# Reordering two PE steps in a group loop, and moving a network's bias from TensorE to VectorE, in a one-core MetaFormer layer

### What is the reference?

```python
# x: (64, 14, 14, 512); D1 = 1024, 8 heads
def gtu2d(x):                      # called on _ln_c(x)
    u = silu(x @ Wu + bu)
    v = silu(x @ Wv + bv)
    r = pos @ rpe_pos_w + rpe_pos_b                # pos: 27 x 27 = 729 relative positions
    for w, b in ((rpe_w1, rpe_b1), (rpe_w2, rpe_b2), (rpe_w3, rpe_b3)):
        r = relu(simple_rms_norm(r)) @ w + b       # 512 x 512 each
    r = relu(simple_rms_norm(r)) @ rpe_out_w + rpe_out_b
    a = r * GAMMA ** dist                          # the convolution's kernel, by channel
    y = fft_convolve(v, a)                         # 14 x 14 positions, by channel
    return u * y @ Wo + bo
def ffn(x):                        # called on _ln_t(t); t: (64, 196, 512)
    ll, lh, hl, hh = haar_dwt2(x)                  # pairs of tokens x pairs of channels
    h = gelu(interp_linear_last(ll, 512) @ fc1_w.T + fc1_b)
    return haar_idwt2(h @ fc2_w.T + fc2_b, lh, hl, hh)
x = x + gtu2d(_ln_c(x))
t = tokens(x); t = t + ffn(_ln_t(t))
```

### What was edited?

It has two parts. In the group loop, the turning of the sums (`make_ll`) now stands after the use of z of block 5 and no longer ahead of it. In the network, the bias matmuls are gone: VectorE reads each product from PSUM, adds bias times `R` (now on all 128 partitions) and writes `pre` to SBUF; ScalarE takes relu (high part alone) and square from `pre`, and VectorE takes the low part as max(pre, 0) - high, in two halves. Layer 0, which has no such bias, is read from PSUM by both engines, and the plain relu is no longer written there either. The biases come in one load, with a layout by partition made on the host.

```diff
@@ rel_mlp, PE
-                        pe.wait_ge(relu_ready, 2 * (use - 2))
+                        pe.wait_ge(lo_ready, use - 2)
                         pe.wait_ge(squared, use - 2)
...
-                                nc.tensor.matmul(banks[6 + i][0:1, 0:HW], ones[:, 0:1], half(T, i),
+                                nc.tensor.matmul(banks[6 + i][:, 0:HW], ones[:], half(T, i),
                                                  start=True, stop=True).then_inc(summed, 1)
-                    if l:
-
-                        if m == 0:
-                            pe.wait_ge(bias_loaded, 16 * (L - 1))
-                            pe.wait_ge(rooted, 2 * l)
-                        for n in range(2):
-                            nc.tensor.matmul(out[n], bias[:, l - 1, c], half(R, n), start=False, stop=True).then_inc(prod, 1)
@@ rel_mlp, ACT
-                    if use >= 2:
-                        act.wait_ge(lo_ready, use - 1)
-                    act.wait_ge(prod, 2 * use + 2)
                     bank = [banks[2 * (use % 3) + n][:, 0:HW] for n in range(2)]
-                    for dst in (relu[:, use % 2], H[l % 2][0][:, m]):
-                        for n in range(2):
-                            ins = nc.scalar.activation(half(dst, n), bank[n], ACT.Relu)
-                        ins.then_inc(relu_ready, 1)
+                    if l == 0:
+                        act.wait_ge(prod, 2 * use + 2)
+                    else:
+                        act.wait_ge(pre_ready, 2 * (use - EC + 1))
+                    for n in range(2):
+                        ins = nc.scalar.activation(half(H[l % 2][0][:, m], n), half(pre[:, use % 2], n) if l else bank[n], ACT.Relu)
+                    ins.then_inc(hi_ready, 1)
                     if use >= 2:
                         act.wait_ge(added, use - 1)
                     for n in range(2):
-                        ins = nc.scalar.activation(half(sq[:, use % 2], n), bank[n], ACT.Square)
+                        ins = nc.scalar.activation(half(sq[:, use % 2], n), half(pre[:, use % 2], n) if l else bank[n], ACT.Square)
                     ins.then_inc(squared, 1)
@@ rel_mlp, DVE
-                    dve.wait_ge(relu_ready, 2 * (use + 1))
-                    nc.vector.tensor_tensor(H[l % 2][1][:, m, :], relu[:, use % 2], H[l % 2][0][:, m, :].bitcast(F32),
-                                            ALU.subtract).then_inc(lo_ready, 1)
+                    bank = [banks[2 * (use % 3) + n][:, 0:HW] for n in range(2)]
+                    if l:
+                        if m == 0:
+                            dve.wait_ge(bias_loaded, 16)
+                            dve.wait_ge(rooted, 2 * l)
+                        if use >= EC + 2:
+                            dve.wait_ge(hi_ready, use - 1)
+                            dve.wait_ge(squared, use - 1)
+                            dve.wait_ge(lo_ready, use - 1)
+                        for n in range(2):
+                            dve.wait_ge(prod, 2 * use + n + 1)
+                            nc.vector.scalar_tensor_tensor(out=half(pre[:, use % 2], n), in0=half(R, n), scalar=bias[:, EC * (l - 1) + m:EC * (l - 1) + m + 1],
+                                                           in1=bank[n], op0=ALU.mult, op1=ALU.add).then_inc(pre_ready, 1)
+                        dve.wait_ge(pre_ready, 2 * (use - EC + 1))
+                    dve.wait_ge(hi_ready, use + 1)
+                    if l == 0:
+                        dve.wait_ge(squared, use + 1)
+                    for n in range(2):
+                        ins = nc.vector.scalar_tensor_tensor(out=half(H[l % 2][1][:, m, :], n), in0=half(pre[:, use % 2], n) if l else bank[n], scalar=0.0,
+                                                             in1=half(H[l % 2][0][:, m, :], n).bitcast(F32), op0=ALU.max, op1=ALU.subtract)
+                    ins.then_inc(lo_ready, 1)
                     dve.wait_ge(squared, use + 1)
@@ group loop, PE
                     if cur:
                         make_u(m)
+                    if cur and m >= 1:
+                        use_z(m - 1)
                     if prev and m == DC - 2:
                         make_ll()
-                    if cur and m >= 1:
-                        use_z(m - 1)
```

More of the change, by code:

```diff
@@ L99, in rel_mlp @@
         pos_w = sb("pos_w", [3, E])
-        bias = sb("mlp_bias", [1, L - 1, E])
+        bias = sb("mlp_bias", [P, (L - 1) * EC])
         gamma = sb("gamma", [P, W_REL])
@@ L105, in rel_mlp @@
         H = [[sb(f"mlp_h{p}{i}", [P, EC, W_REL], F32R) for p in ("hi", "lo")] for i in range(2)]
-        relu_sq = sb("mlp_relu_sq", [P, 2, 2, W_REL])
-        relu, sq = relu_sq[:, 0], relu_sq[:, 1]
+        pre_sq = sb("mlp_pre_sq", [P, 2, 2, W_REL])
+        pre, sq = pre_sq[:, 0], pre_sq[:, 1]
         T = sb("mlp_T", [P, W_REL])
-        R = sb("mlp_R", [1, W_REL])
+        R = sb("mlp_R", [P, W_REL])
         ones = sb("ones", [P, P])
@@ L114, in rel_mlp @@
         interp = sb("interp", [P, EC, LL])
-        fc1 = [relu_sq.rearrange("p a b n -> p (a b n)")[:, 0:HID], env.fc1_place]
+        fc1 = [pre_sq.rearrange("p a b n -> p (a b n)")[:, 0:HID], env.fc1_place]
         banks = [ctx.enter_context(nc.psum_tensor(f"mlp_ps{i}", [P, 512], F32)) for i in range(8)]
@@ L118, in rel_mlp @@
         w_hi, w_lo = sem("mlp_w_hi"), sem("mlp_w_lo")
-        prod, relu_ready, squared, added, lo_ready, summed, rooted = (
-            sem("mlp_" + n) for n in ("prod", "relu", "squared", "added", "lo", "summed", "rooted"))
+        prod, pre_ready, hi_ready, squared, added, lo_ready, summed, rooted = (
+            sem("mlp_" + n) for n in ("prod", "pre", "hi", "squared", "added", "lo", "summed", "rooted"))
         col_summed, col_rooted, col_inverted, coef_ready = (sem("col_" + n) for n in ("summed", "rooted", "inverted", "coef"))
@@ L152, in _ @@
                 sp.dma_start(stage[i], pieces[i][0]).then_inc(staged[i], 16)
-                if i < L - 1:
-                    sp.dma_start(bias[:, i, :], d[f"L0_conv_rpe_b{i + 1}"].unsqueeze(0)).then_inc(bias_loaded, 16)
+                if i == 0:
+                    sp.dma_start(bias[:], d["rpe_b"]).then_inc(bias_loaded, 16)
             sp.dma_start(gamma[:], bass.AP(d["rel_gamma"].tensor, 0, [[0, P], [1, W_REL]])).then_inc(small_loaded, 16)
@@ L163, in _ @@
             sp.wait_ge(lo_ready, EC * L)
+            sp.wait_ge(squared, EC * L)
             sp.wait_ge(added, EC * L)
@@ L204, in _ @@
                                 pe.wait_ge(lo_ready, EC * (l - 1) + k + 1)
-                            three(out[n], [t[:, k, c] for t in w[(l - 1) % 2]], [half(t[:, k, :], n) for t in H[(l - 1) % 2]],
-                                  k == 0, False)
+                            mm = three(out[n], [t[:, k, c] for t in w[(l - 1) % 2]], [half(t[:, k, :], n) for t in H[(l - 1) % 2]],
+                                       k == 0, k == EC - 1)
+                        mm.then_inc(prod, 1)
                         if m == 0 and n == 0:
@@ L231, in _ @@
                     elif n == 0:
-                        pe.wait_ge(relu_ready, 2 * EC * L)
+                        pe.wait_ge(lo_ready, EC * L)
                         pe.wait_ge(squared, EC * L)
@@ L269, in _ @@
                             act.wait_ge(prod, 2 * EC * l)
-                        nc.scalar.activation(half(R, n), banks[6 + n][0:1, 0:HW], ACT.Sqrt, scale=1.0 / E).then_inc(rooted, 1)
+                        nc.scalar.activation(half(R, n), banks[6 + n][:, 0:HW], ACT.Sqrt, scale=1.0 / E).then_inc(rooted, 1)
                 for m in range(EC):
                     use = EC * l + m
-                    if use >= 2:
-                        act.wait_ge(lo_ready, use - 1)
-                    act.wait_ge(prod, 2 * use + 2)
                     bank = [banks[2 * (use % 3) + n][:, 0:HW] for n in range(2)]
-                    for dst in (relu[:, use % 2], H[l % 2][0][:, m]):
-                        for n in range(2):
-                            ins = nc.scalar.activation(half(dst, n), bank[n], ACT.Relu)
-                        ins.then_inc(relu_ready, 1)
+                    if l == 0:
[5 more added lines that the diff above has]
+                    ins.then_inc(hi_ready, 1)
                     if use >= 2:
@@ L1383 @@
     arrays["bu"] = cols(arrays.pop("L0_conv_bu"), DC)
+    arrays["rpe_b"] = np.concatenate([cols(arrays.pop(f"L0_conv_rpe_b{i}"), EC) for i in range(1, 4)], axis=1)
     arrays["rpe_out_b"] = cols(arrays.pop("L0_conv_rpe_out_b"), DC)
```

### What does the profiler show before the change?

How to read it: one execution, slowest core, us unless ns; L and a number is a source line. 1 busy time by engine, 2 the same in 40 slices (tenths; PEclk the granted TensorE clock), 3 DMA queues, 4 the chain that set the end, 5 groups by cost and what they waited for, 6 DMA issues and landing times.

```text
span 2972.5 us, 50388 instructions
## 1 busy us (share of the span) xinstructions
PE 2809.6 (95%) x17050; PEld 2411.1 (81%) x17050; DVE 1945.9 (65%) x3798; ACT 999.5 (34%) x1901; POOL 346.6 (12%) x303
## 2 busy tenths in 40 slices
PE   8999999999689989899999999999999999999998
PEld 6767877777588879678888888888888888888888
DVE  3466556565488888666666666666666666666674
ACT  5233333233223223333333333333333333333333
POOL 2021001011200000011111111111111111111110
PEclk9999999999899989999999999999999999999997
DMA  3356676766699997622222322222222222222320
GB/s 134 138 158 172 174 199 165 189 179 186 135 304 325 289 315 260 224 61 71 72 71 86 91 73 74 71 71 73 89 76 72 71 71 71 71 71 72 90 51 22
DMA packets 327544, 385.22 MB, mean 130 GB/s; under 512 B 89185, under 2 KB 239457, under 8 KB 321966
## 3 DMA queue, kind: packets, MB, share of 16 engines
q1 hardware_dynamic: 204154, 281.08, 31.4%
q10 hardware_dynamic: 123284, 102.79, 12.9%
HBM read 221.20 MB, written 162.53 MB: 129 GB/s over the span
## 4 chain that ended last, share of the span: by engine, by line
PE 42%; DVE 11%; issue 3%; POOL 1%; ACT 1%; SPq 0%; DMA 0%; DVEq 0%; ACTq 0%; POOLq 0%
PE work L1018 21%; PE acc L1018 11%; PE ffn L1018 9%; DVE zh L1255 3%; DVE u L1252 3%; DVE s L1201 2%; DVE r L1197 2%; POOL s L987 1%; DVE zl L1257 1%; ACT u L1139 1%; PE ffn L1043 1%; SPq L938 0%; DVE r L1203 0%; DMA x<-in_fc_wT 0%; DMA x<-w_scratch 0%
## 5 line engine op out<-in xcount | busy, mean ns | idle before, releaser
L1139 ACT ACTIVATE u<-work,bu 128x512 f32<-128x512 f32 (+1 forms) x200 | 136.1, 681 | 845.7 <-PE work L1018 745.3
L752 DVE STREAM_TRANSPOSE T<-xt 128x672 f32<-128x672 f32 x448 | 344.5, 840 | 65.9 <-PE psB L780 50.2
L1287 DVE TENSOR_TENSOR hl<-hf,hh 128x256 fp32r<-128x256 f32 (+1 forms) x400 | 168.3, 421 | 324.9 <-ACT hh L1159 324.9
L1018 PE MATMUL work<-xth,wu_hi 128*128 128x512 f32 (+1 forms) x800 | 315.1, 394 | 10.0 <-DVE xtl L1184 10.0
L1018 PE MATMUL acc<-wo_hi,zh 128*128 128x512 f32 x784 | 313.4, 400 | 11.1 <-DVE zl L1257 11.0
L598 PE MATMUL psVA<-wv_hi,xthA 128*128 128x512 f32 x784 | 322.0, 411 | 0.0
L1018 PE MATMUL work<-xtl,wu_hi 128*128 128x512 f32 (+1 forms) x800 | 314.5, 393 | 0.0
L1018 PE MATMUL work<-xth,wu_lo 128*128 128x512 f32 (+1 forms) x800 | 314.2, 393 | 0.0
L598 PE MATMUL psVA<-wv_lo,xthA 128*128 128x512 f32 x784 | 313.6, 400 | 0.0
L598 PE MATMUL psVA<-wv_hi,xtlA 128*128 128x512 f32 x784 | 313.4, 400 | 0.0
L1252 DVE TENSOR_TENSOR u<-u,y 128x256 f32<-128x256 f32 x392 | 191.1, 487 | 183.5 <-ACT u L1139 182.1
(11 more groups left out here) (133 smaller groups left out, 5617.1 us busy)
## 6 DMA issues: line engine op xcount, KB each, us to landing
y_scratch<-yB ACTq DMA_DIRECT2D x128, 392.0 KB, 8.8
xA<-in_x SPq DMA_DIRECT2D x98, 256.0 KB, 3.4
xt_scratch<-xtA SPq DMA_DIRECT2D x98, 256.0 KB, 3.4
xt<-xt_scratch SPq DMA_DIRECT2D x24, 1024.0 KB, 7.6
x<-in_x SPq DMA_DIRECT2D x24, 1024.0 KB, 5.2
out<-r SPq DMA_DIRECT2D x24, 1024.0 KB, 5.2
y<-y_scratch SPq DMA_DIRECT2D x232, 98.0 KB, 2.6
xt<-rel_kernel SPq DMA_DIRECT2D x256, 74.5 KB, 7.7
```

Source lines behind the costliest of these rows:

```text
L752: tr = nc.vector.transpose(turned[:, :, jj], windows)
L1018: mm = nc.tensor.matmul(out, a[p], b[q], start=(first and i == 0), stop=(last and i == 2))
L1139: nc.scalar.activation(u[:, m % 2, 0:n], work[m % 2][:, 0:n], ACT.Silu, bias=bu[:, m:m + 1]).then_inc(u_ready, 1)
L1287: nc.vector.tensor_tensor(hl[:, m % HR, 0:pairs], hf[:, m % 2, 0:pairs], hh[:, m % HR, 0:pairs].bitcast(F32), ALU.subtract).then_inc(hl_re ...
```

### How long did it take before?

| | before |
|---|---|
| time, median of 3 runs | 2970.34 us (2968.09 to 2974.93) |
| profiled execution | 2974.31 us, span 2972.5 us |
| PE busy | 2809.6 us, 95% of the span, 17050 matmuls |
| DVE busy | 1945.9 us, 65% |
| ACT busy | 999.5 us, 34% |
| POOL busy | 346.6 us, 12% |
| mean granted TensorE clock | 0.977 of full speed |

### What happened to the run time?

Change in run time: -1.6%.

| | before | after |
|---|---|---|
| time, median of 4 runs each | 2972.64 us (2968.09 to 2978.74) | 2925.66 us (2916.25 to 2932.73) |
| ratio | | 0.9839, 95% interval 0.9802 to 0.9875 |
| profiled execution | 2974.31 us, span 2972.5 us | 2932.73 us, span 2930.9 us |
| PE busy | 2809.6 us | 2791.5 us |
| DVE busy | 1945.9 us | 1964.7 us |

A forecast was written before the change was run, and what follows sets the result against it. TensorE was taken to bound both changed stages, so what leaves its queue or idle time counts. From 2970.3 us, 38 us for the group loop and 15 us for the network came off, giving 2917 us, range 2907 to 2933.

The forecast's parts named there:

- The group loop: Group loop: z's 12 matmuls (2.8 us) go ahead of the transposes, covering 23 waits for GpSimd's sums; gain 38 us.
- No new wait in the group loop: Group loop: z is complete before PE reaches it, turned sums come about 1 us later, matmuls needing them stand 5.6 us behind.
- The network, per block: Network: dropping bias matmuls saves PE 1.49 us of each 5.61 us block; twelve blocks give 17.9 us.
- 2 to 4 us off for the boundaries: Network: second layer's weights split on GpSimd, and layer boundaries with the added step, may take back 2 to 4 us.
- The network as a whole: Network: the saving on bias matmuls, less what splits and layer boundaries take back; gain 15 us.
- VectorE's chain: Network: VectorE, idle 3.86 us a block, gets two additions of about 0.5 us; its chain fits in PE's 4.12 us.
- GpSimd's splits as a risk: Network: the second layer's weights, split on GpSimd, may with the layer boundaries take back 2 to 4 us.
- The clock: TensorE: a lower granted clock on the fuller engine, one part of the way to a time of about 2985 us.
- bad case: Late z in every group, lower clock, network VectorE-bound at over 5.6 us a block: about 2985 us; chance of slower 0.01.
- The stages between: Values and the convolution between network and group loop: start earlier and are otherwise unchanged.
- The terms 38 and 15: Forecast gains: 38 us in the group loop and 15 us in the network, taken off 2970.3 us.

### Why the forecast total held, and where its terms were wrong

**The main cause.** The gain comes from the group loop. With its new order alone the kernel went from 2975.19 to 2931.85 us (ratio 0.9839, 0.9793 to 0.9885), and with the network's part alone from 2975.19 to 2969.36 us (0.9975, 0.9958 to 0.9992). PE no longer stands 23 times before the transposes until GpSimd has summed s; it does the 12 matmuls of z in that time.

**The group loop: right mechanism, size too small.** The forecast took the 38.3 us that the list of waits shows. The loop, from its first to its last product with Wo, went from 1687.9 to 1642.7 us, so 45.2 us, or 1.96 us for each of the 23 waits. The idle time of 1.69 us in a row of the timeline counts from the modelled end of a pipelined matmul. The start of the transposes lay 2.09 us behind the start of the matmul ahead of them and lies 0.23 us behind it now. Over the 23 groups this distance fell by 42.1 us (47.4 to 5.3), and the one behind the transposes by 1.4 us more (0.41 to 0.35 us each); 1.7 us of the 45.2 are not placed. So the term was mis-sized by taking the idle time for the distance between starts.

**No new wait in the group loop: right.** The forecast was that nothing new would wait. z of block 5 was complete about 0.4 us before PE would reach it. PE waited 4.1 us in all for z after the change and 4.0 us before. The turned sums were also in time: PE's one wait for their low part (`lll`) stayed at 2.2 us.

**The network, per block: right where nothing disturbs it.** Without the bias matmuls (1.49 us a block) a block was to take 4.12 us instead of 5.61. In the last layer the low parts start 4.02 us apart, so a block gave 1.59 us and not 1.49: the forecast had again taken a duration for a distance between starts. Between the two kernels whose later weights are not split on GpSimd the bias step's move is worth 20.3 us (column sums at 101.7 and 81.4 us), more than the 17.9 us from which the forecast had taken 2 to 4 us off for the boundaries.

**The network as a whole: wrong by 10 us.** Forecast were 15 us, and its layers ended 5.2 us earlier (96.3 instead of 101.5). The step that failed is the statement that VectorE's chain (add, relu on ScalarE, low part, squares) fits into the 4.12 us that PE needs for a block. It fits by a hair, and only undisturbed: with products ready for it the chain took 3.88 us a block, and PE 4.02. It was costed at the undisturbed durations of its instructions. VectorE's low part reads two tensors in SBUF and is held while GpSimd subtracts one tensor in SBUF from another. One pair took 8.41 us, and the next-worst 3.96 us, instead of 0.99. Before the change the low part of a layer with a bias took up to 2.70 us beside GpSimd, instead of 0.92, but VectorE idled 3.87 us in an undisturbed block and PE noticed nothing; the change used that slack up, down to 0.14 us. With the splits of the later weights taken off GpSimd (a DMA copies the weights in place of their low parts, so that arithmetic is left out), the changed kernel's layers ended at 81.4 us, 20.1 us earlier than before. The same removal in the kernel before left them at 101.7 us (101.5). So the subtractions beside the fuller VectorE cost 14.9 us at the end of the layers (96.3 to 81.4), or 13.6 us without a last stretch at the lower clock that is not shown to belong to them. Of the whole time the medians show 7.4 us (2925.66 and 2918.25 us). The forecast did name GpSimd's splits as a risk, but as late weights for PE, at 2 to 4 us with the boundaries; that wait was 0.84 us in the second layer with a bias.

The Trainium skill, "SBUF — State Buffer", section "Who interferes with whom", states: "A DVE instruction with two SBUF inputs contends with a GpSimd instruction that reads SBUF". The same page, section "Summary: rules for kernel authors", says that the second one to issue blocks fully until the first finishes. This case's traces agree: the low part with two SBUF operands was held to the end of GpSimd's work (8.41 us), while in the first layer, where it takes one operand from PSUM, it took 0.98 us beside a subtraction of 4.51 us. The addition of the bias, which also takes one operand from PSUM, took 581 to 597 ns in all of its 24 halves, one of them (at 73.93 us) wholly beside a subtraction.

**The clock.** The forecast held a lower granted clock against the group loop, as a part of its bad case. It fell in the network: 0.57 of full speed from 40 to 48 us and 0.50 from 64 to 74 us, after PE had idled 2.96 us and then 2.15 and 2.61 us, and 0.66 from 90 to 94 us, after 2.78 us. 0.50 is the lower of the two levels, 1.2 GHz, and matmuls of 366 columns then started 0.30 us apart instead of 0.17. In the changed kernel without the later splits on GpSimd the first two stretches have a granted clock of 1.00; so has the third place, though PE idled 3.03 us ahead of it. The 14.9 us between the two kernels divide, by VectorE's timelines, into 2.8 and 7.4 us for the two held pairs and 2.5, 1.6 and 1.3 us at the lower clock behind the idle times, less 0.7 us by which the changed kernel was ahead at its first low part with a bias. In the group loop the granted clock stayed at 0.99 to 1.00. The Trainium skill, "TensorE: Matmul & The Clock Gate", section "Part 1: The HAM clock gate", says that the clock follows how busy the array has been lately. The rows here agree in that every fall came after idle time; the 3.03 us that no fall followed show that the length of one idle time alone does not settle it.

**The stages between: no change shown beyond their wander.** The forecast left them unchanged. The values took 624.8 us before and 623.4 us after, by their matmuls' first and last starts. From the convolution's first matmul to the first product with Wo it took 417.5 us before and 428.1 us after in the profiled runs, and 427.4 us in the kernel before with the later splits taken off GpSimd, whose network and start of the convolution were as before. So the 10.6 us cannot be put down to the change. That a few of them are its own is not ruled out: the four profiled kernels with the new network took 422.5 to 430.9 us here, the three with the old one 417.5 to 427.4. What sets this wander was not looked into.

**Why the total came out.** The terms 38 and 15 make 53 us; the traces give 45.2 and 5.2, so 50.4 us, and the medians 47.0 us. The group loop's 7 us too few made up for most of the network's 10 us too many. That is luck: two errors of opposite sign.

### What carries over to other kernels?

When work moves to VectorE, cost its chain at the durations it will have beside GpSimd, not at the median: look for the longest duration of each form in the trace, and for what GpSimd does in that time. Here an instruction with two SBUF inputs was held beside a GpSimd instruction that reads SBUF until the latter was done, and a slack that hid this is gone once the chain is full. For work of one queue that stands behind another engine's result, the distance between the starts of two matmuls, and not the idle time in the row, is the size of the gain (1.86 and 1.69 us here); putting independent work ahead of the wait got it, as that work (2.8 us) was longer than the wait and its own inputs were there.

### What did the runs show of the hardware that was not expected?

- Cutting GpSimd's instruction in four did not free VectorE: a pair of low parts was held for 3.04 instead of 8.41 us, but the next ones were held too, and GpSimd took 5.65 and 6.28 us for what took 4.65 and 4.91 us. The layers ended 1.2 us earlier (95.1 and 96.3 us), 2.4 us being lost at the first, cut subtraction (6.34 us instead of 4.51).
- Idle time of PE of 2.96 us, and of 2.15 and 2.61 us close together, was followed by matmuls at half clock. In the changed kernel without the later splits on GpSimd neither a wait of 1.22 us between layers nor one of 3.03 us at the end of the last layer was.
- A releaser named in a row can be one that merely ended close by (0.4 us here): 2.15 us stood under GpSimd's `wv_lo`, whose result was not needed, and belonged to VectorE's low part.
